# Scores of batches 8 to 15 as float32r products over rows of high and low parts, and five normalisations moved to GpSimd

## What was changed

For the batches 8 to 15 keys and queries are split: ScalarE writes the product rounded to float32r (the high part), VectorE the difference of the product and that (the low part). Both parts are stored to memory and loaded again so that each group of 32 partitions holds, for each of its 8 dims, the four combinations of high and low parts of keys with those of queries; the four heads of a group stand side by side in the free dimension, for which the rows of two weights are permuted. A score of these batches is then again 16 products of 32 rows and 128 columns, but in float32r. The scores of batches 0 to 7 stay float32. The second normalisation of pairs 0 to 4 is done by GpSimd, as a product and a sum with a scaled mean. The order of projections, transposes and normalisations in the loops is shifted, from pair 3 on above all.

```diff
...
+        keys = nc.dram_tensor("keys", [2, 256 * 2 * PW], f32, kind="Internal").ap()
+        queries = nc.dram_tensor("queries", [FIRST, 256 * PW], f32, kind="Internal").ap()
...
-        zrow = sb("zrow", [4, (L - 1) * 32])
+        QHL = sb("QHL", [128, 2, 2, PW])
+        zrow = QHL[0:4, :, :, :].rearrange("p a b c -> p (a b c)")[:, 0:(L - 1) * 32]
...
-        KT = sb("KT", [128, B, T])
-        KM = sb("KM", [128, 4, B, T])
-        QT = sb("QT", [128, 3, 2, T])
+        KT = sb("KT", [128, 8, T])
+        KM = sb("KM", [128, 4, 8, T])
+        QT = sb("QT", [128, 2, 2, T])
+        Qs = sb("Qs", [128, 2, 4 * PW])
+        Ks = sb("Ks", [128, 2, 8 * PW])
+        KHL = [X2[:, 8 * i:8 * i + 8, :].rearrange("p (a b) t -> p a (b t)", a=2) for i in range(2)]
...
+        def store_part(dram, tile, i, part, ready, count, done):
+
+            w = tile.shape[-1]
+            nc.sync.wait_ge(ready, count)
+            nc.sync.dma_start(bass.AP(dram.tensor, 256 * w * i + 4 * w * part, [[8 * w, 32], [w, 4], [1, w]]),
+                              tile[:, part, :]).then_inc(done, 16)
...
+            sp.wait_ge(conv_done, 1)
+            for i in range(2):
+                store_part(keys, KHL[i], i, 0, k_ready, i + 3, kst_dma[i])
+                store_part(keys, KHL[i], i, 1, k_split, i + 1, kst_dma[i])
+            for i in range(2):
+                sp.wait_ge(kst_dma[i], 32)
+                for odd in range(2):
+                    sp.wait_ge(scored, 2 * i + odd + 2)
+                    w = 2 * PW
+                    sp.dma_start(Ks[odd::2, i, :], bass.AP(keys.tensor, 256 * w * i, [[4 * w, 64], [1, 4 * w]])
+                                 ).then_inc(kld_dma[i], 16)
+            for n in range(FIRST, PAIRS):
+                i, w = n - FIRST, PW
+                store_part(queries, QHL[:, n % 2, :, :], i, 0, q_hi, i + 1, qst_dma[n % 2])
+                store_part(queries, QHL[:, n % 2, :, :], i, 1, q_split, i + 1, qst_dma[n % 2])
+                sp.wait_ge(qst_dma[n % 2], 32 * (i // 2 + 1))
+                if i >= 2:
+                    sp.wait_ge(scored, 2 * n - 2)
+                for odd in range(2):
+                    sp.dma_start(Qs[odd::2, n % 2, :],
+                                 bass.AP(queries.tensor, 256 * w * i + 4 * w * odd, [[8 * w, 32], [0, 2], [1, 4 * w]])
+                                 ).then_inc(qld_dma[n % 2], 16)
...
+                if n < EARLY:
+                    did(g.tensor_scalar(nb2[:, :], mv2[:, :, 0], -1.0, None, ALU.mult))
+                    did(g.tensor_tensor(nb2[:, :], nb2[:, :], rs2[:, :], ALU.mult))
+                    if n == 0:
+                        pool.wait_ge(kst_dma[0], 32)
+                        pool.wait_ge(kst_dma[1], 32)
+                    for bb in range(2):
+                        ins = g.tensor_scalar(X2[:, 2 * n + bb, :], X2s[:, bb, :], rs2[:, bb:bb + 1], nb2[:, bb:bb + 1],
+                                              ALU.mult, ALU.add)
+                    signal(ins, x2_ready, n + 1)
...
-                    for m in range(4):
-                        ins = a.activation(KM[:, m, 4 * c:4 * c + 4, :], keys, ACT.Copy, scale=rowmask[:, m:m + 1])
-                    ins.then_inc(k_ready, 1)
+                    act.wait_ge(k_done, 1)
+                    a.activation(KHL[c - 2][:, 0, :].bitcast(f32r), PB[c % 2][:, :], ACT.Copy).then_inc(k_ready, 1)
...
             def query_evac(n):
-                act.wait_ge(q_proj, n + 1)
-                if n >= 3:
-                    act.wait_ge(scored, 2 * n - 4)
-                a.activation(QT[:, n % 3, :, :], query_bank(n).rearrange("p (b t) -> p b t", b=2),
-                             ACT.Copy).then_inc(q_ready, 1)
+                act.wait_ge(q_proj, max(n + 1, 4) if n >= 2 else n + 1)
+                if n < FIRST:
+                    if n >= 2:
+                        act.wait_ge(scored, 2 * n - 2)
+                    a.activation(QT[:, n % 2, :, :], query_bank(n).rearrange("p (b t) -> p b t", b=2),
+                                 ACT.Copy).then_inc(q_ready, 1)
+                else:
+                    if n >= FIRST + 2:
+                        act.wait_ge(qst_dma[n % 2], 32 * ((n - FIRST) // 2))
+                    a.activation(QHL[:, n % 2, 0, :].bitcast(f32r), query_bank(n), ACT.Copy).then_inc(q_hi, 1)
...
                 exp_batch(2 * n + 1)
                 if n == 1:
                     query_evac(2)
+                    query_evac(3)
                 elif 2 <= n < PAIRS - 2:
-                    x1T_evac(n + 1)
+                    query_evac(n + 2)
                 os_evac(n, 0)
                 exp_batch(2 * n + 2)
                 if n == 0:
                     x1T_evac(2)
                 os_evac(n, 1)
-                if 1 <= n < PAIRS - 2:
-                    query_evac(n + 2)
+                if 1 <= n < PAIRS - 3:
+                    x1T_evac(n + 2)
...
+            def keys_low(i):
+                dve.wait_ge(k_ready, i + 3)
+                v.tensor_tensor(KHL[i][:, 1, :].bitcast(f32r), PB[i][:, :], KHL[i][:, 0, :], ALU.subtract).then_inc(k_split, 1)
+
+            keys_low(0)
+            keys_low(1)
...
+            def queries_low(n):
+                dve.wait_ge(q_hi, n - FIRST + 1)
+                v.tensor_tensor(QHL[:, n % 2, 1, :].bitcast(f32r), query_bank(n), QHL[:, n % 2, 0, :],
+                                ALU.subtract).then_inc(q_split, 1)
...
-                if n >= 1:
+                if 1 <= n < FIRST - 1:
                     normalise(n - 1)
                 clip_half(4 * n + 3)
+                if 2 <= n < PAIRS - 2:
+                    queries_low(n + 2)
+                if n >= FIRST - 1:
+                    normalise(n - 1)
                 if n == 0:
                     first_residual(4)
                 if 1 <= n < PAIRS - 4:
                     first_norm(n + 4)
-                if n >= 2:
-                    norm2(n - 2)
-                    x2_max(n - 2)
                 clip_half(4 * n + 4)
                 clip_half(4 * n + 5)
+                if n >= 2:
+                    x2_max(n - 2)
...
-            pe.wait_ge(k_ready, 4)
+            pe.wait_ge(k_split, 2)
...
             def score(b):
-                pe.wait_ge(q_ready, b // 2 + 1)
+                n = b // 2
+                if n < FIRST:
+                    pe.wait_ge(q_ready, n + 1)
                 if b >= 1:
                     pe.wait_ge(exped, b)
                 if b == 0:
                     pe.wait_ge(km_ready, 2)
                     pe.wait_ge(yT_ready, 4)
+                if b // 2 >= FIRST:
+                    pe.wait_ge(qld_dma[n % 2], 32 * ((n - FIRST) // 2 + 1))
+                    pe.wait_ge(kld_dma[b // 4 - 2], 32)
                 for m in range(4):
                     for j in range(4):
-                        ins = mm(PA[:, 512 * j + 128 * m:512 * j + 128 * m + 128], KM[32 * j:32 * j + 32, m, b, :],
-                                 QT[32 * j:32 * j + 32, (b // 2) % 3, b % 2, :])
+                        o = PA[:, 512 * j + 128 * m:512 * j + 128 * m + 128]
+                        if n < FIRST:
+                            ins = mm(o, KM[32 * j:32 * j + 32, m, b, :], QT[32 * j:32 * j + 32, n % 2, b % 2, :])
+                        else:
+                            kc, qc = 512 * m + 128 * (b % 4), PW * m + 128 * (b % 2)
+                            ins = mm(o, Ks[32 * j:32 * j + 32, b // 4 - 2, kc:kc + 128].bitcast(f32r),
+                                     Qs[32 * j:32 * j + 32, n % 2, qc:qc + 128].bitcast(f32r))
...
             def to_heads(n):
                 pe.wait_ge(on_ready, n + 1)
-                pe.wait_ge(q_ready, min(n + 3, PAIRS))
-                if 4 <= n + 3 < PAIRS:
-                    pe.wait_ge(x1T_ready, n + 3)
+                pe.wait_ge(q_ready, FIRST)
+                if n >= 1:
+                    pe.wait_ge(q_split, min(n, FIRST))
...
+                    project(3)
                 elif 2 <= n < PAIRS - 2:
-                    x1_turn(n + 1)
+                    project(n + 2)
                 if last:
                     x_turn(0)
                 if n >= 2:
                     out_project(n - 2)
                 weigh_half(4 * n)
                 weigh_half(4 * n + 1)
-                if n >= 1:
+                if 1 <= n < FIRST - 1 or last:
                     to_tokens(n - 1)
                 if not last:
                     score(2 * n + 2)
                     if n == 0:
                         x1_turn(2)
-                    if n >= 1:
+                    if 1 <= n < PAIRS - 3:
+                        x1_turn(n + 2)
+                    if 1 <= n < FIRST - 1:
                         to_heads(n - 1)
+                    elif n >= 1:
+                        to_tokens(n - 1)
                 else:
                     pe.wait_ge(exped, 2 * PAIRS)
                     gate_up(0)
                 weigh_half(4 * n + 2)
                 weigh_half(4 * n + 3)
```

(33 more changed lines are left out.)

## What the kernel has to compute

```python
x = _layernorm(x + (x + ssm(x)))
q = (x @ W_q.T).reshape(B, -1, 16, 8).transpose(0, 2, 1, 3)
k = (ctx @ W_k.T).reshape(B, -1, 16, 8).transpose(0, 2, 1, 3)
v = (ctx @ W_v.T).reshape(B, -1, 16, 8).transpose(0, 2, 1, 3)
s = jnp.clip(jnp.einsum('bhqd,bhkd->bhqk', q, k) / np.sqrt(8), -50.0, 50.0)
e = jnp.exp(s)
attn = e / jnp.sum(e, axis=-1, keepdims=True)
o = jnp.einsum('bhqk,bhkd->bhqd', attn, v).transpose(0, 2, 1, 3).reshape(B, -1, 128)
x = _layernorm(x + mask * (o @ W_o.T))   # then the feed-forward layer
```

## Baseline

| | |
|---|---|
| time, median of 2 runs | 156.19 us (155.24 to 157.13) |
| profiled execution | 156.5 us, span 154.7 us |
| mean granted clock of TensorE | 0.906 |
| PE busy | 107.7 us (70%) |
| DVE busy | 126.0 us (81%) |
| ACT busy | 100.3 us (65%) |
| POOL busy | 79.0 us (51%) |
| DMA | 8.18 MB, mean 53 GB/s |

### One profiled run, no edit

The page is one execution under the profiler, slowest core; times in us unless marked ns, Lnnn a source line. Parts: engine busy times, 40 slices in busy tenths (PEclk is TensorE's granted clock), DMA queues, the critical chain, the costliest instruction groups (busy, mean ns, idle before and its releaser), DMA issues.

```text
span 154.7 us, 4839 instructions
## 1 busy us (share of the span) xinstructions
PE 107.7 (70%) x1898; PEld 81.6 (53%) x1898; DVE 126.0 (81%) x376; ACT 100.3 (65%) x174; POOL 79.0 (51%) x116
## 2 busy tenths in 40 slices
PE   0044994797389899999999984957593866556530
PEld 0043763696268677777877764634353444343410
DVE  6999999926979965979788897898749599999731
ACT  3794399900165878787687864941773889999610
POOL 8689996075536332326244240411415267777751
PEclk9999999569999999999999999995558799999855
DMA  3891389700000000000000000000000100011111
GB/s 90 265 344 40 93 246 395 311 4 0 0 4 0 4 4 0 6 0 6 4 0 4 4 0 0 4 4 0 0 2 0 36 0 34 34 38 34 34 34 34
DMA packets 3584, 8.18 MB, mean 53 GB/s; under 512 B 646, under 2 KB 1799, under 8 KB 3435
## 3 DMA queue, kind: packets, MB, share of 16 engines
q1 hardware_dynamic: 3386, 7.07, 13.1%
q10 hardware_dynamic: 176, 0.82, 1.5%
HBM read 6.75 MB, written 1.13 MB: 51 GB/s over the span
## 4 chain that ended last, share of the span: by engine, by line
PE 40%; DVE 26%; ACT 11%; issue 9%; DMA 8%; POOL 3%; ACTq 0%; DVEq 0%; POOLq 0%
PE PB L794 16%; PE PA L794 15%; DMA Tz<-kpad 7%; PE PB L1012 4%; DVE st L506 4%; ACT Tz L386 4%; DVE U L645 3%; DVE U L690 2%; DVE Tz L627 2%; ACT X L322 2%; PE PB L946 2%; ACT U L462 2%; PE PB L927 2%; DVE U L754 2%; DVE sm L741 2%
## 5 line engine op out<-in xcount | busy, mean ns | idle before, releaser
L386 ACT ACTIVATE Tz<-PA 128x2048 f32<-128x2048 f32 x16 | 30.0, 1878 | 12.5 <-PE PA L794 12.5
L627 DVE TENSOR_SCALAR Tz<-Tz 128x1024 f32<-128x1024 f32 x32 | 21.5, 697 | 2.9 <-ACT Tz L386 2.9
L794 PE MATMUL PA<-QT,KM 32*128 32x128 f32 x512 | 18.8, 282 | 1.9 <-ACT Tz L386 1.6
L794 PEld LDWEIGHTS PA<-QT,KM 32*128 32x128 f32 x512 | 15.9, 186 | 6.0 <-issue 5.2
L273 POOL TENSOR_SCALAR ve<-mv 128x2 f32<-128x2 f32 x8 | 3.7, 462 | 29.1 <-DVE mv L509 29.1
L794 PE MATMUL PB<-Tz,vx 128*32 128x128 f32 x512 | 17.5, 276 | 0.1
L794 PEld LDWEIGHTS PB<-Tz,vx 128*32 128x32 f32 x512 | 12.9, 109 | 3.1 <-issue 1.5
L946 PE MATMUL PB<-Ws,U 128*128 128x128 f32 x16 | 3.9, 333 | 13.6 <-DVE U L681 13.6
L794 PE MATMUL PB<-x1T,Ws 128*128 128x256 f32 (+1 forms) x24 | 11.1, 546 | 2.7 <-ACT Vc L340 2.2
L1012 PE MATMUL PB<-Ws,U 128*128 128x128 f32 x64 | 11.0, 323 | 2.5 <-ACT U L462 2.5
L255 POOL COPY vx<-Vc 128x128 f32<-128x128 f32 x16 | 8.0, 500 | 8.1 <-PE PB L794 7.4
(11 more groups left out here) (104 smaller groups left out, 270.0 us busy)
## 6 DMA issues: line engine op xcount, KB each, us to landing
Tz<-kpad SPq DMA_DIRECT2D x1, 2048.0 KB, 10.7
x<-xrev SPq DMA_DIRECT2D x4, 256.0 KB, 4.2
x1T<-ctxT SPq DMA_DIRECT2D x2, 512.0 KB, 7.2
xp<-xprm SPq DMA_DIRECT2D x1, 1024.0 KB, 12.7
out<-U SPq DMA_DIRECT2D x8, 128.0 KB, 1.9
Wf<-wfn ACTq DMA_DIRECT2D x1, 768.0 KB, 4.8
Ws<-heads_w SPq DMA_DIRECT2D x1, 384.0 KB, 6.5
rowsB<-rows SPq DMA_DIRECT2D x1, 192.0 KB, 5.9
```

Source lines behind the costliest of these rows:

```text
L386: a.activation(Eb[:, h:h + 2, :].rearrange("p u k -> p (u k)"), PA[:, :], ACT.Exp, scale=float(DH) ** -0.5).then_inc(exped, 1)
L627: v.tensor_scalar(Eb[:, u % 4, :], Eb[:, u % 4, :], E50, EM50, ALU.min, ALU.max).then_inc(clipped, 1)
L794: return t.matmul(o, l, r, start=start, stop=stop)
```

## On the chip

The edit cost 3.5% of the run time.

The changed kernel took 166.74 us (median of 11 runs, 161.57 to 167.91) beside 157.38 us (median of 10, 155.24 to 159.47) for the kernel before; the ratio is 1.0349, 95% interval 1.0262 to 1.0436. Most runs of the changed kernel had a lower granted clock, so the ratio leaves them out, and the trace read here is of an execution without that, of the same code in a second series (162.88 us, span 161.1 us, ratio in that series 1.0356, interval 1.0283 to 1.0429).

What follows compares the result with a forecast made beforehand. The prediction took TensorE to bound the attention loop, with VectorE holding a pair at about 6.3 us once scores were cheaper. It summed 156.2 - 2.5 (loop savings) + 1.0 (memory wait) = 154.7 us, range 151.5 to 158.8.

Steps and rivals of the forecast that it cites:

- TensorE is the bound, so its savings arrive: Attention loop, 75 to 90 us: TensorE busy 14.79 of 15.00 us, so cheaper scores were expected to shorten the pairs.
- a low part by its 0.4 us of length: VectorE in the attention loop: each pair gains a low part of the queries, estimated at 0.4 us.
- VectorE be simply full at 6.3 us a pair: Attention loop: VectorE stays near 5.9 us busy and, with its waits, holds a pair at about 6.3 us.
- the 0.5 us that it took off each of some three pairs: Attention loop: 0.5 us saved in each of some three pairs, from 6.80 to about 6.3 us.
- the 1 us that it took off the last pair: Last pair of the attention loop: perhaps 1 us saved, since fewer side jobs remain there.
- The saving of the score itself: Scores of batches 8 to 15: 1.17 us falls to 0.55, about 0.6 us saved each, 4.8 us over eight.
- GpSimd's normalisation: Pairs 0 to 4: VectorE loses the second normalisation, 0.60 us, to GpSimd.
- The way of the queries through memory: Store 1.9 us, load 4.2 us: first such pair waits about 1.5 us, later less; 1 us charged in all.
- The strongest way to the other side: Full 4.2 us loads make every pair wait and TensorE's clock fall: about 160 us; slower by over 2% had chance 0.26.
- where the forecast had 2.5: Attention loop: 2.5 us saved in all, from some three pairs and the last one, before the memory charge.

## Looking back

### Why the prediction was wrong

The forecast was 154.7 us, 1% faster; the kernel became 3.5% slower (ratio 1.0349, interval 1.0262 to 1.0436).

**The main cause, which the forecast never priced.** TensorE works in order, and the changed kernel puts the transposes of x1 (the first layer's result, from which the next queries are made) behind a wait for the low part of the queries, since both use the same part of a PSUM tile. VectorE computes that low part only after two clips of 0.7 us. TensorE stood idle 1.24, 0.97 and 1.04 us for it in three pairs, and a round of VectorE, TensorE, VectorE, TensorE and ScalarE hung behind each wait, down to the next exponential. Pairs that had taken 6.80 us took 7.86 and 7.46. With nothing changed but the low part ahead of the two clips, the ratio fell from 1.0356 to 1.0233 (1.0158 to 1.0309); these two ratios come from different series and their intervals overlap a little. The traces are firmer. They hold five pairs between the first and the sixth residual of VectorE, the first three of them at a granted clock of 1.00 in every trace of this table:

| kernel | pairs 1 to 3, us | pairs 4 and 5, us |
|---|---|---|
| before the change | 20.42 | 15.47 |
| changed | 22.78 | 17.03 |
| changed, scores read as float32 | 23.14 | 18.24 |
| changed, queries without stores and loads | 22.84 | 16.40 |
| changed, normalisations on VectorE | 22.83 | 17.84 |
| changed, low part first (two traces) | 20.54, 20.42 | 16.69, 16.63 |
| low part first and queries without stores and loads | 20.47 | 16.74 |
| both, and normalisations on VectorE | 19.56 | 15.22 |

The low part's place accounts for 2.2 to 2.4 of the 2.4 us lost in the first three pairs, and none of the other edits lowers them by itself. That is the largest single part of the 6.4 us by which the span grew, not the whole: 2.2 us came at the start, 1.6 us in the last two pairs and 0.3 us behind them. Of the 1.6 us the new place of the low part gave 0.3 to 0.4 back; in that stretch the granted clock fell as well (0.66 from 100 to 105 us in the changed kernel), and the rest of this loss is not divided further by these runs.

**The step that failed: TensorE is the bound, so its savings arrive.** A busy share of 14.79 in 15.00 us was read as one engine with others below it. VectorE and ScalarE had only 0.6 and 1.4 us less to do per pair (13.41 and 11.61 us busy in the same 15.00), and each pair handed work back and forth among them several times. The forecast took off work and added a low part by its 0.4 us of length, and let VectorE be simply full at 6.3 us a pair. It should have asked who waits for the new 0.4 us and what stands before it in VectorE's order. The length was right (0.42 us measured), the place was the cost. So the 0.5 us that it took off each of some three pairs came out as 0.66 to 1.06 us more, and the 1 us that it took off the last pair with such scores as 1.5 us more. Its pair of 6.3 us was seen only with the low part first, the queries' stores and loads left out and the normalisations back on VectorE: 6.26 us, with VectorE busy for 14.74 of 15.00 us. That the number agrees is partly luck, for the forecast had counted those normalisations as taken off VectorE.

**The saving of the score itself** was near: 0.50 us measured against 0.6 forecast (16 instructions in 0.67 us, 32 in 1.17). But reading the same operands as float32 moved the time only from a ratio of 1.0356 to 1.0408, with overlapping intervals, and the five pairs by at most 1.6 us, of which 0.4 lie in the first three.

**GpSimd's normalisation** was counted as 0.60 us off VectorE and nothing else. Alone, its return to VectorE gave nothing (22.83 us for the first three pairs against 22.78; the last two ran partly at a lower clock); once the low part came first and the queries no longer went through memory, it gave 37.2 - 34.8 = 2.4 us over the five pairs. In the changed kernel VectorE's reduction over the normalised pair waited for GpSimd only once, for 0.27 us. With the low part first it waited 0.19 to 1.35 us, and with the queries' way left out as well 0.27 to 1.38 us, since GpSimd's chain of root, scaled mean and two passes then ended late for it. So this wait grew as the others went, and it is no part of what the first three pairs had lost.

**The way of the queries through memory** was charged 1 us in all. The waits ahead of four scores were 0.57, 0.50, 0.74 and 2.53 us, where the forecast had 1.5 us for the first and less for the later ones. Most of them hid other waits: without the stores and loads of the queries (the scores then read the high parts only) five pairs took 39.2 us instead of 39.8, and the ratio fell only from 1.0356 to 1.0321, with overlapping intervals. The charge was of about the right size; it was the wrong candidate for the loss. The strongest way to the other side that the forecast named was this one: full waits for the loads and a fall of the granted clock inside the loop, for about 160 us. Its number came near the measured time by luck: the loads landed in 3.0 us and not 4.2, the clock stayed at 1.00 from 50 to 100 us, and 22.78 us for three pairs became 22.84 without the way through memory.

**The start** was left out. It is the other large loss: the first residual came 2.2 us later than before. The transposes after the convolution began 0.35 us later, and the first exponential 1.2 us later (45.10 against 43.90), with the granted clock at 0.81 from 40 to 45 us where it had been 1.00. The stretches before and after the change (columns: us, PE, PEld, DVE, ACT, POOL, PEclk, DMA, GB/s), first the kernel before, then the changed one:

```profile
40.00:45.00 5.00, 3.70 (x48) 2.95 (x48) 4.22 (x16) 2.14 (x4) 1.52 (x4) 1.00 0.02 3
```

```profile
40.00:45.00 5.00, 3.35 (x39) 2.55 (x39) 4.39 (x17) 1.04 (x3) 1.49 (x4) 0.81 0.02 3
```

The first score and the products after it carry most of the delay, first the kernel before, then the changed one:

```profile
42.66 1.17 PE L794 MATMUL PA<-QT,KM 32*128 32x128 f32 x32 [0.25 <-ACT QT L378]
44.76 0.60 PE L794 MATMUL PB<-x1T,Ws 128*128 128x256 f32 x2
```

```profile
43.01 2.05 PE L865 MATMUL PA<-QT,KM 32*128 32x128 f32 x32 [0.26 <-ACT QT L429]
46.69 0.60 PE L865 MATMUL PB<-x1T,Ws 128*128 128x256 f32 x2
```

The same float32 score took 2.05 us, at a granted clock of 0.55 from 43 to 44 and 0.50 from 44 to 46 us, and 1.17 us before, at 1.00. TensorE was 0.35 us late when it began and 1.93 us late at the second projection of queries, so about 1.6 of the 2.2 us arose while the clock was low.

Ahead of this TensorE had been idle 2.60 us in the changed kernel (to 37.08) and 0.95 us in the kernel before (to 36.74). Every other variant of the changed kernel also showed a clock below 1.00 there, from 0.50 to 0.92, but one of them fell to 0.56 after TensorE had been idle for only 0.92 us, as in the kernel before; so that idle time alone doesn't explain it. Nor do VectorE's passes over the feed-forward weights, which took 3.42 us beside GpSimd's additions and 1.28 before: in two variants whose additions began late they took 1.28 and 1.29 us, and still the granted clock there was 0.56 and 0.74 and the first residual came 2.2 and 3.1 us later than before. Between 38 and 42 us TensorE was thinly used in the kernel before too, busy for 1.71 of 4 us, and its clock held. Why the clock falls there stays open, and so does whether the change causes it: the kernel before is seen in one trace only, and the keys' way through memory and their low parts, which every variant kept, were not taken out.

**What is left.** With the low part first, the queries without stores and loads and the normalisations on VectorE, five pairs took 34.8 us, 1.1 less than before the change, where the forecast had 2.5. That is what float32r, the shifted order of the loop and scores of high parts alone give together; no run separates them. The whole kernel was still 1% slower (1.0106, interval 1.0032 to 1.0179). In its trace, of an execution longer than the median, the first residual came 4.2 us later than before and the stretch behind the sixth took 2.2 us more, so the loss then lay outside these pairs.

### What to carry to other kernels

When an operation is added to a loop in which several engines hand work back and forth, price its place and not its length: ask what stands before it in its engine's order, which engine waits for it in order, and what hangs behind that wait; a PSUM tile that it keeps occupied is such a wait. Waits hide one another, and a wait that is small now can set the pace once a larger one is gone. So undoing one suspect that gives nothing doesn't clear it: undo the largest first and then the others on top, and compare a stretch of the trace in which the granted clock is the same in all of them (here the first three pairs) as well as the whole time. Work moved to GpSimd has to be placed against VectorE's long passes, not only counted as taken off.

### What the runs showed of the hardware

VectorE and GpSimd slow one another far more than their lengths suggest. GpSimd's pass over 128x2 took 0.23 us while VectorE was idle:

```profile
74.76 0.23 POOL L315 TENSOR_SCALAR nb<-mv 128x2 f32<-128x2 f32 x1
```

It took 1.28 us (and 1.31 a pair earlier) when it began 0.04 us (0.02) after the first of two clips of VectorE, and then ended with the second. The other way round, three passes of VectorE over 128x512 took 1.28 us before the change and 3.41 to 4.53 us where GpSimd's additions of 128x512 had begun before them or less than 0.5 us after them; where the additions began 1.0 and 1.7 us after them, they took 1.28 and 1.29 us. The Trainium skill, page "SBUF — State Buffer", section "SBUF: two separate sides", describes the port pair that GpSimd shares with some of VectorE's operations as an exclusive lock, held for a whole instruction, and not as a split of bandwidth. These numbers agree with it in that the later one waits for far longer than its own length; that the small pass outlasted both clips, and did not come in between them, no run here explains.

A float32r product of 32 rows by 128 columns is one instruction where float32 takes two, and sixteen of them in four row groups took 0.67 us against 1.17 for the 32, both at a granted clock of 1.00: less than half is saved.
